# Two transformer layers in one block, without a join of all engines between them

## What was changed

The two blocks become one, in which each engine's program of layer 1 follows that of layer 0 directly. The clear of all of layer 0's semaphores and the join of all engines are gone. The semaphores of the first experts stay allocated (their list is now `lasting`). Those of the first attention are given back by name, so that the second attention gets the same ones, and GpSimd clears them one by one after its last low part of layer 0. A new semaphore, `cleared`, is waited for by the four other engines before they touch the second attention's semaphores; SyncE waits for it before the last weight load of that stage. GpSimd waits for all of the first experts' chunks before it writes to the second attention's tiles. TensorE issues one additional small matmul (128 columns, its result is not read) at the start of layer 1. The remaining statements are the same, indented less.

```diff
+            cleared = sems(nc, lasting, "a0", "cleared")["cleared"]
...
-                experts0 = experts(nc, temporary, first, "x0", x, NT, psum, con, conb, stream, 0, CH0, small[0], E0, golden_route, range(RING, CH0), 5, 4)
...
-            nc.clear_and_free_semaphores(first)
-            nc.all_engine_barrier()
             with ExitStack() as place:
+                rotary_weights, load_rotary_weights, split_rotary_weights = load_rotary(nc, layer1, place, lasting, dram)
+                experts0 = experts(nc, place, lasting, "x0", x, NT, psum, con, conb, stream, 0, CH0, small[0], E0, golden_route, range(RING, CH0), 5, 4)
+            with ExitStack() as place:
+                for sem in first:
+                    nc.release_semaphore(sem)
                 a1 = sems(nc, second, "a1", A1_SEMS)
...
-                with nc.Block() as block:
...
+        with nc.Block() as block:
+            @block.sync
+            def _(sp):
...
+                for c in range(RING, CH0 + RING - 1):
+                    stream.load(sp, c)
+                sp.wait_ge(cleared, 1)
+                stream.load(sp, CH0 + RING - 1)
+                sp.wait_ge(a1["x_out"], NS)
...
+            @block.gpsimd
+            def _(pool):
...
+                for c in range(RING, CH0):
+                    stream.low(pool, c)
+                pool.wait_ge(stream.s["used"], 1)
+                for sem in first:
+                    last = pool.sem_clear(sem)
+                last.then_inc(cleared, 1)
+                pool.wait_ge(stream.s["used"], CH0)
+                attention1["gpsimd"](pool)
+                experts1["gpsimd"](pool)
...
+            @block.scalar
+            def _(act):
...
+                act.wait_ge(cleared, 1)
+                attention1["scalar"](act)
...
+            @block.vector
+            def _(dve):
...
+                dve.wait_ge(cleared, 1)
+                attention1["vector"](dve, experts0["added"])
...
+            @block.tensor
+            def _(pe):
+                attention0["tensor"](pe)
+                experts0["tensor"](pe)
+                pe.wait_ge(cleared, 1)
+                keep_clock(pe, bank_of(psum)(7)[:, 0:P], conb[:, M_ID:M_ID + P], conb[:, M_ID:M_ID + P], 1)
+                attention1["tensor"](pe)
+                experts1["tensor"](pe)
```

More of the change, by code:

```diff
@@ L1532, in build @@
             cols0 = place.enter_context(nc.sbuf_tensor("a0_cols", [P, 3], f32))
+            cleared = sems(nc, lasting, "a0", "cleared")["cleared"]
             attention0 = linear_attention(nc, place, first, x, psum, con, a0, dram, (w0, wo0, wr0, cols0), stream)
-        layer1, temporary = ExitStack(), ExitStack()
+        layer1 = ExitStack()
         with layer1:
-            with temporary:
-                rotary_weights, load_rotary_weights, split_rotary_weights = load_rotary(nc, layer1, temporary, lasting, dram)
-                experts0 = experts(nc, temporary, first, "x0", x, NT, psum, con, conb, stream, 0, CH0, small[0], E0, golden_route, range(RING, CH0), 5, 4)
[L1541 to L1549, removed]
-                with nc.Block() as block:
[L1552 to L1593, removed]
-            nc.clear_and_free_semaphores(first)
-            nc.all_engine_barrier()
-            with ExitStack() as place:
@@ L1602, in build @@
                 experts1 = experts(nc, place, second, "x1", xo, NS, psum, con, conb, stream, CH0, CH1, small[1], E1, top_route, range(RING, CH1), 11, 8)
[L1603 to L1634, removed]
@@ new lines, in load_router @@
+        def load_router(sp, layer):
+            router, side, sel, came, _ = small[layer]
+            sp.dma_start(router[0][:, :, :], dram[f"r{layer}"]).then_inc(came, 16)
+            if layer == 0:
+                sp.dma_start(side[:, 0:1], dram["temp"].broadcast_to([P, 1])).then_inc(came, 16)
+            else:
+                sp.dma_start(side[:, 0:E1], dram["ebias"].broadcast_to([P, E1])).then_inc(came, 16)
+            sp.dma_start(side[:, E1:], dram["tie"]).then_inc(came, 16)
+            sp.dma_start(sel[:, :], dram[f"sel{layer}"].rearrange("r c p -> r (c p)").bitcast(bf16)).then_inc(came, 16)
@@ new lines, in build @@
+        with nc.Block() as block:
+            @block.sync
+            def _(sp):
+                attention0["sync"](sp)
+                sp.dma_start(conb[:, :], dram["conb"].bitcast(bf16)).then_inc(small[0][3], 16)
+                load_router(sp, 0)
+                for c in range(RING):
+                    stream.load(sp, c)
+                load_router(sp, 1)
+                sp.wait_ge(a0["x_out"], 2)
+                load_rotary_weights(sp)
+                for c in range(RING, CH0 + RING - 1):
+                    stream.load(sp, c)
+                sp.wait_ge(cleared, 1)
+                stream.load(sp, CH0 + RING - 1)
+                sp.wait_ge(a1["x_out"], NS)
+                for c in range(CH0 + RING, CH0 + CH1):
+                    stream.load(sp, c)
+                sp.wait_ge(experts1["done"], 1)
+                sp.dma_start(out.rearrange("(i p) d -> p i d", p=P), xo[:, :, :]).then_inc(stored, 16)
+                sp.wait_ge(stored, 16)
+            @block.gpsimd
+            def _(pool):
+                attention0["gpsimd"](pool)
+                experts0["gpsimd"](pool)
+                for c in range(SOON):
+                    stream.low(pool, c, 3)
+                pool.wait_ge(experts0["xhat"], 2)
+                stream.low(pool, SOON)
+                pool.wait_ge(experts0["routed"], 1)
+                for c in range(SOON + 1, RING):
+                    stream.low(pool, c)
+                split_rotary_weights(pool)
+                for c in range(RING, CH0):
+                    stream.low(pool, c)
+                pool.wait_ge(stream.s["used"], 1)
[5 more added lines that the diff above has]
+                experts1["gpsimd"](pool)
+                for c in range(CH0, CH0 + CH1):
+                    stream.low(pool, c, 3 if c < CH0 + RING + EARLY else 1)
+            @block.scalar
+            def _(act):
+                attention0["scalar"](act)
+                experts0["scalar"](act)
+                act.wait_ge(cleared, 1)
+                attention1["scalar"](act)
+                experts1["scalar"](act)
+            @block.vector
+            def _(dve):
+                attention0["vector"](dve)
+                experts0["vector"](dve, a0["x_out"], attention0["added"])
+                dve.wait_ge(cleared, 1)
+                attention1["vector"](dve, experts0["added"])
+                experts1["vector"](dve, a1["x_out"], attention1["added"])
+                experts1["added"](dve, 0, 1, experts1["done"])
+            @block.tensor
[6 more added lines that the diff above has]
+                experts1["tensor"](pe)
```

## What the kernel has to compute

```python
x = x + linear_attention(layernorm(x), ...)      # 8 heads, chunks of 128 tokens, gated state
x = x + experts_8(layernorm(x), ...)             # golden-zone routing, F = 256, all 8 experts computed
x = x + rotary_attention(layernorm(x), ...)      # 16 heads of 16, RMS norm inside, causal
x = x + experts_16_and_shared(layernorm(x), ...) # top 4 of 16, F = 176, and a shared part of 352
```

## Baseline

| | |
|---|---|
| time, median of 3 runs | 276.67 us (275.46 to 276.75) |
| the profiled execution | 276.33 us, span 274.5 us on its slowest core, core 4 |
| spans of the 8 cores | 270.7 to 274.5 us |
| PE (TensorE) busy | 244.0 us, 89% |
| DVE (VectorE) busy | 184.3 us, 67% |
| ACT (ScalarE) busy | 125.6 us, 46% |
| POOL (GpSimd) busy | 109.8 us, 40% |
| share of the chain that ended last | PE 37%, DVE 11%, ACT 2% |

### Profiler output for the unedited kernel

The page is one execution under the profiler, slowest core; times in us unless marked ns, Lnnn a source line. Parts: engine busy times, 40 slices in busy tenths (PEclk is TensorE's granted clock), DMA queues, the critical chain, the costliest instruction groups (busy, mean ns, idle before and its releaser), DMA issues.

```text
span 274.5 us, 4550 instructions; the slowest of 8 cores (270.7 to 274.5 us)
## 1 busy us (share of the span) xinstructions
PE 244.0 (89%) x1673; PEld 192.0 (70%) x1681; DVE 184.3 (67%) x411; ACT 125.6 (46%) x248; POOL 109.8 (40%) x103
## 2 busy tenths in 40 slices
PE   7798598799999999996799699998979399999995
PEld 2677475487787888896386365554638299999994
DVE  3786375849796878561885867873676959854473
ACT  2474936134435353331322348567527027666441
POOL 6414770020998525300140033263605307988400
PEclk9799779999999999999599989999999989999999
DMA  5999100393023233238100000000039401661001
GB/s 142 275 330 297 78 2 0 110 291 70 0 63 111 65 108 90 85 115 233 57 0 0 0 2 0 4 1 0 2 92 268 158 0 60 174 175 57 2 0 38
DMA packets 10165, 24.41 MB, mean 89 GB/s; under 512 B 1824, under 2 KB 3360, under 8 KB 10016
## 3 DMA queue, kind: packets, MB, share of 16 engines
q1 hardware_dynamic: 10144, 24.13, 30.1%
HBM read 23.86 MB, written 0.26 MB: 88 GB/s over the span
## 4 chain that ended last, share of the span: by engine, by line
PE 37%; DVE 11%; ACT 2%; issue 1%; DVEq 0%; ACTq 0%
PE psum L70 8%; PE psum L71 7%; PE psum L72 7%; PE psum L1399 2%; PE psum L1374 2%; PE psum L1415 2%; PE psum L1402 2%; DVE a_mx L1233 1%; DVE a_rinv L1253 1%; PE psum L795 1%; PE psum L1377 1%; PE psum L1404 1%; PE psum L79 1%; DVE x_ms L969 1%; PE psum L1350 1%
## 5 line engine op out<-in xcount | busy, mean ns | idle before, releaser
L163 POOL TENSOR_TENSOR ring_lo<-ring_raw,ring_hi 128x256 fp32r<-128x256 f32 (+1 forms) x71 | 82.1, 1186 | 110.8 <-ACT ring_hi L157 83.7
L70 PE MATMUL psum<-x_xT_hi,ring_hi 128*128 128x256 f32 (+1 forms) x166 | 57.5, 346 | 5.3 <-DVE x_gat L725 4.7
L71 PE MATMUL psum<-x_xT_lo,ring_hi 128*128 128x256 f32 (+1 forms) x166 | 54.3, 327 | 0.0
L72 PE MATMUL psum<-x_xT_hi,ring_lo 128*128 128x256 f32 (+1 forms) x166 | 54.2, 327 | 0.0
L660 ACT ACTIVATE x_sil<-psum 128x256 f32<-128x256 f32 (+1 forms) x41 | 18.8, 467 | 51.7 <-PE psum L72 51.6
L725 DVE TENSOR_TENSOR x_gat<-psum,x_sil 128x256 f32<-128x256 f32 (+1 forms) x41 | 21.5, 526 | 28.0 <-PE psum L72 25.3
L751 DVE TENSOR_TENSOR x_h_lo<-x_h,x_h_hi 128x256 fp32r<-128x256 f32 (+1 forms) x41 | 38.7, 943 | 1.2 <-ACT x_h_hi L674 1.1
L70 PEld LDWEIGHTS psum<-x_xT_hi,ring_hi 128*128 128x128 f32 x166 | 32.2, 194 | 7.9 <-issue 4.8
L157 ACT ACTIVATE ring_hi<-ring_raw 128x768 fp32r<-128x768 f32 x41 | 33.6, 841 | 2.7 <-DMA ring_raw<-in_f 2.7
L72 PEld LDWEIGHTS psum<-x_xT_hi,ring_lo 128*128 128x128 f32 x166 | 32.0, 193 | 2.9
L71 PEld LDWEIGHTS psum<-x_xT_lo,ring_hi 128*128 128x128 f32 x166 | 32.0, 193 | 2.3
(11 more groups left out here) (303 smaller groups left out, 436.2 us busy)
## 6 DMA issues: line engine op xcount, KB each, us to landing
ring_raw<-in_f SPq DMA_DIRECT2D x41, 384.0 KB, 4.4
l_rope<-in_rope SPq DMA_DIRECT2D x1, 1090.0 KB, 11.4
e_sel<-in_sel SPq DMA_DIRECT2D x1, 800.0 KB, 14.1
l_w_raw<-in_w SPq DMA_DIRECT2D x1, 768.0 KB, 6.0
con<-in_con SPq DMA_DIRECT2D x1, 528.5 KB, 8.0
x<-in_x SPq DMA_DIRECT2D x2, 256.0 KB, 4.3
a_w_raw<-in_w SPq DMA_DIRECT2D x1, 512.0 KB, 7.1
e_sel<-in_sel SPq DMA_DIRECT2D x1, 512.0 KB, 8.6
```

The source lines that it names most:

```text
L70: pe.matmul(out, w_hi, x_hi, start=first, stop=False, skip_group_check=True)
L71: pe.matmul(out, w_hi, x_lo, start=False, stop=False, skip_group_check=True)
L72: return pe.matmul(out, w_lo, x_hi, start=False, stop=last, skip_group_check=True)
L163: last = pool.tensor_tensor(self.of(c).lo[:, part], self.of(c).raw[:, part], self.of(c).hi[:, part].bitcast(f32), ALU.subtract)
```

## Expected

The prediction took the kernel to be bound by TensorE and short chains between engines, with the boundary gap on the path; 276.67 - 2.24 (gap) - 0.1 (clock) = 274.3 us, 8 times in 10 within 272.7 to 276.3.

## Measured

New time over old: 0.9916, so faster.

Over 20 runs each the changed kernel took 273.64 us (272.64 to 276.03) and the kernel before 276.44 us in the median. The ratio is 0.9916, 95% interval 0.9891 to 0.9941: faster by 0.84%, which is 2.3 us; the two medians themselves lie 2.8 us apart. In the profiled executions the spans of the eight cores are 270.15 us in the mean against 273.0 us.

A forecast was written before the change was run, and what follows sets the result against it.

The forecast's parts named there:

- The gap and its removal: Layer boundary, last down product to VectorE's add: 2.39 us on the path become a 0.15 us semaphore, saving 2.24 us.
- The 73 clears on GpSimd: After GpSimd's last split of layer 0: 13.7 us of room, 0.19 us a clear; expected to take less.
- The strongest way to a slower kernel: At the boundary: a clear costs 0.3 us, 73 take 22 us, kernel ends at about 282.4 us; no separate chance.
- ScalarE's earlier table load: At the layer boundary: the load, done early, wins nothing, as VectorE leads.
- The clock: TensorE behind the boundary: idle shrinks to about 1.6 us, full clock may be kept; 0.1 us given for this.
- The feared other outcome: Projections starting at 138 us: a later half clock covers them and gives back 1 to 3 us; no separate chance.
- The rest of layer 1 moves forward unchanged: Layer 1 behind the boundary: only moves forward, its weights being loaded already; no gain or loss of its own.
- The sum: Whole kernel: 276.67 - 2.24 - 0.1 = 274.3 us; faster by over 0.5% given 0.68.

The follow-up runs named there:

- the kernel with the artificial gap: Changed kernel, one block, with 33 of the 73 clears put behind the last chunk of the first experts; 276.39 us, ratio 1.0008 to the old kernel.
- the second comparison: The changed kernel itself against the old kernel, on the chip where 33 clears were put late; 272.79 us, ratio 0.9888.

## Afterwards

### Why the prediction was right, and in which step it was not

**The main cause.** The change takes 2.26 us out of the path between the last product of layer 0 and the first vector operation of layer 1: 2.37 us before, 0.11 us after, on every core. With 33 of the changed kernel's 73 clears put behind the last product, so that the same gap (2.38 us) came back in one block and without joins, the time was that of the old kernel (ratio 1.0008, 0.9990 to 1.0025); without the gap it was 0.9888 (0.9855 to 0.9922) on the same chip and 0.9916 (0.9891 to 0.9941) in the first comparison.

**The gap and its removal: right.** I read 2.39 us from the end of TensorE's product to the add, put 0.15 us for a semaphore in its place and got 2.24 us; measured were 0.11 us and 2.26 us. The gap counted in full because no engine had work of its own in it, and because VectorE, which leads the next stage, has nothing to do but wait for that product. What it consists of came out only from kernels with the old parts put back: with two blocks the gap was 0.9 us, with the explicit join between them too mostly 1.25 us.

**The 73 clears on GpSimd: right.** From GpSimd's last work of layer 0 to the add I counted 13.7 us of room for them, 0.19 us each, and expected less. With all of them held back until the last product the gap grew to 5.08 us, which makes 0.068 us each: 5.0 us in all, hidden with over 8 us to spare. The strongest way to a slower kernel, 0.3 us a clear, is off by a factor of four.

**ScalarE's earlier table load: right.** It moved from behind the boundary to 3.5 us ahead of it, and the stage that uses it, from the add to the first projection, takes 7.87 us either way.

**The clock: kept, as I held possible, but its term missed.** I expected TensorE to idle for about 1.6 us and to keep 2.4 GHz, and gave 0.1 us for it in the filler matmuls behind the boundary. It did keep it (granted clock 1.00 from 127 to 135 us, where it was 0.50), and that stretch gained nothing: add to first projection took 7.87 us before and after. Even with the half clock held to 138 us, when all clears stood on the path, the step was 7.87 us: VectorE sets it. The feared other outcome, a half clock that comes later and covers the projections, did not come. Before, TensorE stood idle for 4.3 us on the slowest core; its clock went to 0.50 and was back at 1.00 at 137 us, after filler matmuls from 132.2 us on. The Trainium skill, "TensorE: Matmul & The Clock Gate", section "What's actually happening", has it that the half clock is the rest state and activity lifts it. The trace agrees, with these times. The length of one idle stretch does not settle whether the clock falls: with 1.95 us at a stretch, in the kernel without the small matmul, no core of eight lost it, and with 0.9 and 1.6 us around the small matmul, in the kernel with two blocks, one core of eight did.

**"The rest of layer 1 moves forward unchanged": missed by 0.4 us.** The sum had nothing for this part. From the first projection to the end the eight cores took 136.35 us in the mean before and 135.93 us after. A second stretch of half clock sits at 150 to 165 us, at the start of the rotary attention's scores. Before, six of eight cores had it; after, three of eight. Core 0 is one that had it before and not after. Windows of core 0 before, then after:

```profile
155.00:160.00 5.00, 4.41 (x17) 2.51 (x17) 2.72 (x8) 2.08 (x4) 1.22 (x2) 0.66 0.00 0
```

```profile
155.00:160.00 5.00, 5.00 (x28) 3.15 (x28) 3.31 (x7) 2.66 (x5) 2.12 (x3) 1.00 0.02 3
```

From the first transposed maxima of that attention to the first vector work of the second experts a core without the fall took 42.85 us and core 0 before took 44.07 us, 1.2 us more. Three cores fewer make 3 x 1.2 / 8 = 0.45 us in the mean, about the 0.42 us that was found; core 6 before, where the stretch was longer, lost some 1.4 us more, so the account is rough. That the boundary caused this is not shown: the kernel with the artificial gap had it on five cores and the changed kernel beside it again on three, and eight cores of one execution each are few. A fall on fewer cores could let the slowest of eight gain more than the gap, as with the 3.1 us of the second comparison; that too is not shown.

**The sum.** 274.3 us was forecast. The measured median is 273.64 us; the ratio applied to the old median makes 274.1 us. The gap carries 2.26 us of it. That the sum lands within 0.2 us of the 274.1 us is in part luck: it started 0.2 us too high, had 0.1 us for a clock that gave nothing, and had nothing for the stretch behind the first projection.

### What to carry to other kernels

Between two stages that depend on each other in full, read the time from the end of the last producer to the start of the first consumer: all above the 0.1 us of a semaphore is the price of the boundary. Here, where VectorE led on both sides of the comparison, the mean core gained 2.4 us from a gap 2.27 us shorter. Semaphores that must be used again can be cleared one by one on an engine that is idle anyhow; at 0.07 us each, count them and see that they fit in front of the first wait for them. Before placing a filler matmul, ask whether the clock falls without it and whether a matmul leads the next stage: here, with 1.95 us idle, the clock was kept without it, and where the clock did fall, the stage took the same 7.87 us.

### What the runs showed of the hardware that I had not expected

The boundary is not one cost but three: leaving a block, which joins the engines, 0.8 us; an explicit join right behind it, 0.35 us; clearing all of layer 0's semaphores, about 1.1 us, by what is left of 2.37 us. The clearing costs less there than the 5.0 us that 73 clears one by one take on GpSimd, and was still the dearer one, as it stood on the path.

The kernel before took 276.44 and 276.2 us in two comparisons and 287.43 us in the one on another chip. The difference is TensorE's granted clock in layer 1. The profile's page of the kernel without the small matmul has it by slices (a fortieth of the span each, in tenths, rounded down):

```profile
PEclk9799899999999999999988688888888688888887
```

The first half is as elsewhere; then 8, and 6 in two falls, stand in place of 9 up to the end. In windows of that kernel:

```profile
165.00:200.00 35.00, 34.56 (x278) 20.00 (x278) 20.68 (x37) 20.86 (x41) 14.78 (x21) 0.81 0.01 1
...
225.00:265.00 40.00, 39.83 (x298) 38.89 (x297) 19.69 (x48) 21.29 (x46) 26.16 (x14) 0.81 0.29 80
```

0.81 is neither of the two levels of idle and busy, and it held on all eight cores from 140 us on, apart from the falls to 0.50; the changed kernel had 1.00 in these two windows in its own two profiled executions. The Trainium skill, "TensorE: Matmul & The Clock Gate", section "Seeing it yourself", describes a limit of the peak current that takes a die to 13/16 of the clock, 81.2%. The traces of that chip agree with the figure; those of the other comparisons show 1.00 under the same work. With a whole die the runs do not agree, and the measurement decides: in an execution of the kernel before on that chip, cores 0 and 1 had mean granted clocks of 0.99 and 0.96 and cores 2 and 3, of the same die, 0.89 and 0.87. Nor is it bound to that chip: in one execution of the changed kernel on the chip of the last comparison, two cores of a die had 0.86 and 0.87 and it took 287.45 us. Times are therefore compared on one chip, and with the clocks of the cores beside them: 285.17 us there is the faster kernel, and 276.44 us here is the slower one.
